# Unread half-precision products on TensorE and an early table load in a step-by-step recurrence

### What does this kernel compute?

```python
def _L1_ffn_ref(x, W, V, gamma, beta):
    B, T, H = (x.shape[0], x.shape[1], W.shape[0])      # 32, 1024, 64
    Wx = jnp.einsum('bti,hi->bth', x, W)
    flat = Wx.reshape(B * T, H)
    mean = jnp.mean(flat, axis=0)
    var = jnp.var(flat, axis=0)
    Wx = ((flat - mean) * jax.lax.rsqrt(var + BN_EPS) * gamma + beta).reshape(B, T, H)
    Vt = V.T

    def step(yt, wx_t):
        yt = jax.nn.sigmoid(wx_t + yt @ Vt)
        return (yt, yt)
    y0 = jnp.zeros((B, H), dtype=Wx.dtype)
    _, ys = jax.lax.scan(step, y0, jnp.swapaxes(Wx, 0, 1))
    return jnp.swapaxes(ys, 0, 1)
...
t = t + _L1_attn_ref(_ln_t(t), ...)
t = t + _L1_ffn_ref(_ln_t(t), ...)
```

### Which lines change?

Behind the products of every step TensorE issues two more, of 512 and of 96 columns, from a new half-precision tile filled with ones. They write to PSUM banks 7 and 6, which nothing reads, and signal nobody. The step's own products now go round banks 0 to 3 and not 0 to 7. VectorE fills the new tile once, ahead of the loop. ScalarE loads the table that holds the sigmoid once, ahead of the loop.

```diff
+IDLE = 512
...
-        t = alloc(nc, ctx, "rn", dict(yx=([P, NCH, B], F32), up=([P, NH, HB], F32)))
+        t = alloc(nc, ctx, "rn", dict(yx=([P, NCH, B], F32), up=([P, NH, HB], F32), idle=([P, IDLE], F16)))
...
             def _(pe):
-                pe.wait_ge(s.zero, 1)
+                def keep_clock():
+
+                    pe.matmul(ps[:, 7, 0:IDLE], t.idle[:, 0:P], t.idle[:, :], start=True, stop=True)
+                    pe.matmul(ps[:, 6, 0:96], t.idle[:, 0:P], t.idle[:, 0:96], start=True, stop=True)
+
+                pe.wait_ge(s.zero, 2)
                 with pe.Fori(0, LOOPS) as it:
...
                         for k in range(0, C, Q):
-                            mm = pe.matmul(ps[k:k + Q, n % 8, 0:B], f.vw[:, k:k + Q], t.yx[:, n, :], start=True, stop=True)
+                            mm = pe.matmul(ps[k:k + Q, n % 4, 0:B], f.vw[:, k:k + Q], t.yx[:, n, :], start=True, stop=True)
                         mm.then_inc(s.pre, 1)
+                        keep_clock()
...
             def _(act):
+                act.preload_act_table_set("sigmoid_and_others")
                 act.sem_inc(s.y, ONE)
...
-                        act.activation(t.yx[0:C, (n + 1) % NCH, :], ps[0:C, n % 8, 0:B], ACT.Sigmoid).then_inc(s.y, 1)
+                        act.activation(t.yx[0:C, (n + 1) % NCH, :], ps[0:C, n % 4, 0:B], ACT.Sigmoid).then_inc(s.y, 1)
...
                 dve.memset(t.yx[0:C, 0, :], 0.0).then_inc(s.zero, 1)
+                dve.memset(t.idle[:, :], 1.0).then_inc(s.zero, 1)
```

### Where does the old version spend its time?

One profiled execution on the slowest core, in us unless ns is written; L12 is line 12 of the kernel. 1 busy time (PEld: TensorE's weight loads), 2 busy tenths in 40 slices (PEclk: granted clock), 3 DMA queues, 4 the chain that ended last, 5 costly groups with the idle time before them and its releaser, 6 DMA issues. The chain is left out here.

```text
span 5472.2 us, 119806 instructions
## 1 busy us (share of the span) xinstructions
PE 4056.2 (74%) x49790; PEld 2189.3 (40%) x49790; DVE 2870.3 (52%) x3623; ACT 2050.1 (37%) x3728; POOL 311.4 (6%) x281
## 2 busy tenths in 40 slices
PE   1778878887887788788778846445999999745554
PEld 0334433333443343344334413444666666322232
DVE  5554555555455545554555447223888888422111
ACT  0443344344334433443443332001444444433332
POOL 1001000100100010011001011000000000000000
PEclk9899889988998999899899976556999999955555
DMA  6000000000000000000000041000000000000000
GB/s 116 9 9 11 7 13 9 5 13 13 9 5 13 9 9 9 13 9 5 13 10 12 1 95 36 4 4 7 8 11 8 11 8 12 1 0 15 15 15 15
DMA packets 48930, 80.58 MB, mean 15 GB/s; under 512 B 25276, under 2 KB 33604, under 8 KB 48548
## 3 DMA queue, kind: packets, MB, share of 16 engines
q1 hardware_dynamic: 44899, 63.58, 5.5%
q0 software_dynamic: 3648, 10.90, 0.9%
HBM read 49.09 MB, written 25.37 MB: 14 GB/s over the span
## 5 line engine op out<-in xcount | busy, mean ns | idle before, releaser
L448 PE MATMUL ps<-conv_hi,cw_glu_hi 128*128 128x512 f16 x2048 | 790.6, 386 | 67.5 <-DVE conv_lo L642 67.5
L449 PE MATMUL ps<-conv_lo,cw_glu_hi 128*128 128x512 f16 x2048 | 791.1, 386 | 0.0
L450 PE MATMUL ps<-conv_hi,cw_glu_lo 128*128 128x512 f16 x2048 | 789.2, 385 | 0.0
L537 ACT ACTIVATE conv_th<-ps,cw_bglu 128x512 f32<-128x512 f32 x256 | 175.9, 687 | 1072.9 <-PE ps L450 1072.9
L1649 PE MATMUL ps<-rn_yx,fw_vw 128*32 128x32 f32 x4096 | 331.3, 252 | 315.8 <-ACT rn_yx L1660 313.6
L628 DVE STREAM_TRANSPOSE conv_zw<-conv_zs 128x2048 f32<-128x2048 f32 x128 | 473.4, 3698 | 148.9 <-ACT conv_zs L504 148.9
L651 DVE TENSOR_SCALAR conv_th<-conv_th 128x512 f32<-128x512 f32 x256 | 109.3, 427 | 782.9 <-ACT conv_th L537 782.4
L429 PE MATMUL ps<-conv_zw,cw_toep 64*32 64x64 f32 x16384 | 364.1, 260 | 183.6 <-issue 139.3
L504 ACT ACTIVATE conv_zs<-ps,cw_bwin 128x512 f32<-128x512 f32 x512 | 330.5, 685 | 342.6 <-DVE conv_zw L632 245.1
L429 PEld LDWEIGHTS ps<-conv_zw,cw_toep 64*32 64x32 f32 x16384 | 332.9, 136 | 256.3 <-issue 256.2
L411 PE MATMUL ps<-conv_u,cw_win_hi 128*32 128x512 f16 x2048 | 229.7, 438 | 227.1 <-ACT conv_zs L504 206.1
(11 more groups left out here) (333 smaller groups left out, 6418.6 us busy)
## 6 DMA issues: line engine op xcount, KB each, us to landing
conv_xio<-in_x_dram SPq DMA_DIRECT2D x32, 512.0 KB, 5.3
prep_xall<-in_x_dram SPq DMA_DIRECT2D x8, 1024.0 KB, 29.5
conv_tokens<-conv_xio POOLq DMA_DIRECT2D x16, 512.0 KB, 4.4
aw_x<-conv_tokens SPq DMA_DIRECT2D x8, 1024.0 KB, 22.9
attn_residual<-tn_res SPq DMA_DIRECT2D x32, 256.0 KB, 3.0
at_tin<-attn_residual SPq DMA_DIRECT2D x32, 256.0 KB, 3.7
out_dram<-aw_x SPq DMA_DIRECT2D x8, 1024.0 KB, 9.1
prep_rows<-kernel_rows SPq DMA_DIRECT2D x16, 256.0 KB, 6.7
```

Source lines behind the costliest of these rows:

```text
L448: pe.matmul(o, w.glu_hi[:, k, col], t.hi[:, k, tok], start=(k == 0), stop=False)
L449: pe.matmul(o, w.glu_hi[:, k, col], t.lo[:, k, tok], start=False, stop=False)
L450: mm = pe.matmul(o, w.glu_lo[:, k, col], t.hi[:, k, tok], start=False, stop=(k == CH - 1))
```

### How fast was the old version?

| | |
|---|---|
| time, median of 2 runs | 5466.39 us (5466.25 to 5466.52) |
| the profiled execution's own time | 5473.82 us |
| its span | 5472.2 us |
| TensorE's mean granted clock over the span | 0.836 |
| first and last matmul of the recurrence start at | 4811.7 and 5456.3 us |
| ScalarE sigmoids in the recurrence | x1024, 191 ns each |
| ScalarE table loads in the recurrence | x16, 1283 ns each |

### What was expected?

The prediction took the recurrence to be bound by the circle of TensorE's products and ScalarE's sigmoid. Table loads (17 us) plus the raised clock (97 us) summed to 114 us saved, giving 5352 us, range 5325 to 5415.

### Did it help?

Slower: a run takes 4.6% more time than it did.

The changed kernel took 5721.20 us (two runs, 5716.28 and 5726.13 us) against 5466.39 us before: a ratio of 1.0457, 95% interval 1.0429 to 1.0484. It is 255 us slower.

The account below looks back on a forecast made before the run.

Parts of the forecast that it names:

- that the unread products would raise the clock to 1.00 within a few steps: In the recurrence: unread products keep TensorE busy during ScalarE's work, so its clock rises from 0.50 to 1.00 and stays.
- The way named as the strongest to the other side: In the recurrence: clock stays at 0.50, unread products need some 0.6 us, a step about 0.8 us, giving 5640 us.
- the 0.11 given to slower: Chance given to the changed kernel being slower by over 2%: 0.11.
- The gain from a raised clock: In each recurrence step: shorter own products (62 ns) and closer starts (36 ns), about 95 ns, 97 us over 1024 steps.
- That the unread products fit at full clock: In each step: about 0.35 us of unread products behind 0.1 us of own streaming cost nothing in a 0.52 us period.
- The table load: At the head of the 16 loop bodies: an early load removes 15 exposed loads, 1.16 us per wrap, 17 us saved.

### Why was the prediction wrong?

**The main cause.** TensorE's clock was granted at 0.50 (1.2 GHz) through the whole recurrence, before and after the change. At that clock the two unread products are longer than the time in which TensorE would have waited for the sigmoid. TensorE takes its queue in order, so each step's own products stood 0.32 us behind a finished sigmoid where they had stood 0.05 us. The unread products hold the queue for 0.62 us a step: 0.51 us for their 608 columns, by the 0.427 us that 512 columns take at this clock, and about 0.11 us left over where the two kinds of products meet. A step went from 0.613 to 0.873 us; over 1023 steps that is 266 us, less 17 us of table loads. With the 512 columns left out and all else of the change kept, at the same clock of 0.50, the step was 0.613 us again. With the clock raised by a burst of unread products ahead of the loop, and the loop exactly as changed, the step was 0.550 us and the kernel took 5408.0 us (one run), against 5485.6 us for the kernel before on that chip.

**The step that failed: that the unread products would raise the clock to 1.00 within a few steps.** They never raised it, though TensorE's records fill 200.00 of 200 us. The forecast took a TensorE that is kept busy for what lifts the clock, and had no row that showed a loop like this one lifting it. The records overlap, too: one of 512 columns lasts 607 ns, and the next product starts 0.40 us behind its start, so 200.00 of 200 us does not mean that columns stream all the time. What the runs put in its place has two halves. The mix of a step (its own products, then 512 and 96 columns) did not lift the clock from 0.50 in 1024 steps, with ones or with real data in the tile. The same mix held the clock at 1.00 once a burst of 32 products of 512 columns had lifted it. The step's own products alone did not even hold it: with the burst and without unread products in the loop the clock fell back after about ten steps. Four unread products of 512 columns in each step did lift it, by the third step. Which property of the mix decides, the amount that streams or the pauses between, was not separated. The Trainium skill (TensorE: Matmul & The Clock Gate, "What's actually happening") says that the throttled state is the default and that activity releases it. By the rule in its table "Why this matters for your kernels", keeping TensorE busy leads to the full clock. The four-product run and the burst agree; the changed kernel, busy in 200.00 of 200 us of records at 0.50, shows that busy records are not enough.

**The way named as the strongest to the other side was what happened.** It put the clock at 0.50, a step at about 0.8 us and the time at 5640 us, among the 0.11 given to slower. The mechanism was right and the size short: a step was 0.873 us. With 0.6 us for the unread products it left 0.2 us for the step's own; the starts in the trace show 0.62 us behind 0.25 us. That is 0.07 us a step, 75 us in all, most of the gap between 5640 and 5721.

**The gain from a raised clock was sized too high.** The forecast had 95 ns a step, from a product of the convolution at its fastest and slowest (its two parts, 62 and 36 ns, add to 98). Measured at 1.00, the own product lasts 204 ns at the median where 186 were forecast, and the four records 0.26 us and not 0.22. The same working puts the product at 260 ns at 0.50, where the trace had 248: it gave the clock too large a share of a short product. In the first steps behind the burst, with no unread products in the loop, a step took 0.545 us: 68 ns less. Had the clock risen, 17 + 1024 x 0.063 = 82 us would have gone, some 5385 us and not 5352.

**That the unread products fit at full clock came out nearly, but not by its own sum.** It had 0.35 us of unread products behind 0.1 us of own work, in a period of 0.52 us. At 1.00 they hold the queue for 0.36 us, as forecast, but the own products hold it for 0.19 us. That makes 0.55 us, more than the 0.52 of its own period; the step without unread products turned out at 0.545 us, so that only 5 ns a step are lost. The gain of the clock, sized too high, hid the own work, sized too low.

**The table load was right.** 17.4 us were forecast; with the early load as the only change the loop was 17.2 us shorter and the kernel 0.31% faster (0.22 to 0.41). The load itself lasts 1283 ns in the trace, the figure that the Trainium skill has (ScalarE: Activation LUTs, "What ACT_TABLE_LOAD costs"). The page adds a drain for each switch to another set; the loads here repeated the set in use, and a wrap cost 1.16 us in all, less than the load alone, since part of it ran while TensorE worked.

### What carries over to other kernels?

Judge unread work by the granted clock of the stretch where it runs, not by the engine's busy share: first see whether it can raise the clock from the state in which the loop begins, and then whether it can hold it. If it cannot raise it, it is plain extra length in an in-order queue, at half speed, and it lands on the path as soon as it outlasts the wait it was to fill. Here a burst of 9.7 us ahead of the loop turned a loss of 4.6% into a gain of 1.4% (one run) with the loop unchanged.

### What did the runs show of the hardware?

- The granted clock of this loop depends on where it starts: the same loop ran 1024 steps at 0.50 when it began at 0.50, and 1024 steps at 1.00 when it began at 1.00.
- The clock stood at 0.50 in a stretch where TensorE's records cover 100%, and the contents of the operands, all ones or real data, made no difference: 893.4 us of loop in both.
- Doubling the clock takes only 18% off a small fp32 product (250 to 204 ns) and 11% off the step (0.613 to 0.545 us). As an estimate, the 46 ns saved are half of the part that scales with the clock, so 92 of the 250 ns scale and 158 do not; this is rough, as the ends of the records are modelled.
- Fp32 products behind half-precision ones start some 0.10 us later than the columns of those take, at either clock: behind four times 512 columns 1.81 us against 1.71 at 0.50 and 0.97 against 0.86 at 1.00, behind 512 and 96 columns 0.62 us against 0.51 and 0.36 against 0.26.
